# Two small pieces of the first loads move from SyncE's queue to ScalarE's

## The chip, the cores and the metric

The kernel runs on the 8 cores of one Trainium2 chip. Every core runs the same program on its own 256 of the 2048 rows, with no exchange between the cores: each gets all rows of x, its own first, and all weights. The metric is the device time in microseconds of the slowest core.

## The reference

One transformer block without a causal mask, with one head of width 256, in fp32. The layer norms have no weights.

```
x = x + layernorm(attention(layernorm(x)))        # x: 2048 x 1024
x = x + layernorm(ffn(layernorm(x)))
attention: qkv = n @ Wqkv + bqkv                   # Wqkv: 1024 x 768
           out = softmax(q k^T / 16) v @ Wo + bo   # Wo: 256 x 1024
ffn:       (silu(n @ W_gate^T) * (n @ W_up^T)) @ W_down^T    # hidden 2752
```

## The kernel before

TensorE multiplies in a reduced form of fp32, so each product of two fp32 matrices is made of three: every operand is split into a high part (a copy by ScalarE, written `..._high`) and a low part (the rest, by VectorE or GpSimd, written `..._low`), and high x high, high x low and low x high are summed in PSUM. So each matrix that arrives is first copied by ScalarE, then subtracted, and then used.

There is no scheduler. Each engine has a list of instructions written out by hand in its own function (`sp`, `pool`, `act`, `dve`, `pe`), runs it in that order and waits on semaphores. A transfer adds 16 to its semaphore when all of it has landed. All loads are issued by SyncE; ScalarE issues only one, an output at the very end.

The start of a core concerns the change. SyncE issues the two own tiles of 128 rows (`rows_raw`, tiles 0 and 1, each in a left and a right half of 512 columns, L323), then the query weights `wq_raw` in two halves of 4 x 256 columns per partition (L325), then the key weights `wkt_raw` (L327), the biases (L328), and the further rows and transposed rows of x.

VectorE takes the statistics of tile 0 by halves (L659, L661), GpSimd makes the reciprocal standard deviation (L383 to L386), and VectorE writes the normalized rows `xn_own` (L715). Then the same for tile 1. TensorE, which warms up with 32 transposes of the identity (L960), transposes the normalized rows, four blocks of 128 into each of two PSUM banks per tile (L953). ScalarE copies these columns into `xt_first` (L434, `first_columns_high`), and copies wq's halves (L438, `wq_half_high`). Its order at the start, which is not changed, is:

```
first_columns_high(0)
wq_half_high(0)
first_columns_high(1)
wq_half_high(1)
first_wkt_mean()
```

TensorE's first large products are the queries: 32 products with `wq_high` (L981), which need the copies of both tiles and of wq, and 16 with `wq_low` (L986), which GpSimd makes (L401). Then come the products of the queries with the key weights (`g_t`), for which VectorE needs the mean of wkt (L733), and the attention scores, softmax, values and the feed-forward part, whose weights come in 33 items through 8 slots.

Of the kernel before, what the change touches and what calls it, by code (L numbers as in the profile page):

```python
# [24 lines left out]
P = 128  # L25
# [8 lines left out]
BANK = 512  # L34
# [28 lines left out]
XT = PIECES * BLOCKS  # L63
POOL_PIECES = (4, 5, 7, 9, 11)
EARLY_ITEMS = 2
SHARED_ROWS = 8
FIRST_ROWS = (8, 4)

# [22 lines left out]
def transformer_block(nc, x, xt, wq, wkt, wv, wo, bqkv, bo, wffn, out):  # L91
# [5 lines left out]
    def at(name, kb, shape, dt=F32):  # L97
        return nc.alloc_sbuf_tensor_at(name, [P] + shape, dt, offset=base + int(kb * KB))
# [3 lines left out]
    rows_raw = at("rows_raw", 0, [TILES, C])  # L102
# [11 lines left out]
    wq_raw, wq_low = at("wq_raw", 64, [KC, D]), at("wq_low", 64, [KC, D], F32R)  # L114
# [84 lines left out]
    own_loaded = [[sem(f"own_loaded{t}_{h}") for h in range(HALF)] for t in range(QT)]  # L199
    x_loaded = {t: sem(f"x_loaded{t}") for t in range(QT, TILES)}  # L200
    wq_loaded = [sem(f"wq_loaded{h}") for h in range(HALF)]
# [42 lines left out]
    def cols(i, width=P):  # L244
        return slice(i * width, (i + 1) * width)

    def rows_high(t):
        return rows_high_a[:, t, :] if t < 8 else rows_high_b[:, t - 8, :]

    def piece(p):  # L250
        return slice(KP * p, KP * p + KP)

    def xt_split(part, g, columns):

        return xt_first[:, 2 * g:2 * g + 2, 1 - part, :, columns]

    def first_bank(t, g):

        return 2 * t + g if t < QT else 6 + g
# [19 lines left out]
    def wait_piece_used(engine, j):  # L279

        b, p = divmod(j, PIECES)
        if p == PIECES - 1:
            engine.wait_ge(s_ready, QT * (b + 1))
        else:
            engine.wait_ge(xt_used, (PIECES - 1) * b + p + 1)
# [6 lines left out]
    def wait_slot_free(engine, n):  # L292

        before = n - SLOTS
        if before < GU_ITEMS:
            c, which = before // 4, before % 4 // 2
            engine.wait_ge(gu_ready, 2 * group(c, QT - 1) + (1 + which if c < FULL else 2))
        else:
            engine.wait_ge(item_used, before - GU_ITEMS + 1)

    def item_cols(n):

        return 4 * 2 * REST if 4 * FULL <= n < GU_ITEMS else ITEM

    def rows_given_up(s):

        return 2 * s + 2 + (1 if 2 * s + 2 > SHARED_ROWS else 0)

    with nc.Block() as block:

        @block.sync
        def _(sp):
            def load_rows(t):
                sp.dma_start(rows_raw[:, t, :], x[cols(t), :]).then_inc(x_loaded[t], 16)

            def load_xt(j):
                if j >= RING:
                    wait_piece_used(sp, j - RING)
                sp.dma_start(xt_raw[j % RING][:], xt[j // PIECES, :, piece(j % PIECES), :]).then_inc(xt_loaded[j % RING], 16)

            for t in range(QT):
                for h in range(HALF):
                    sp.dma_start(rows_raw[:, t, cols(h, BANK)], x[cols(t), cols(h, BANK)]).then_inc(own_loaded[t][h], 16)  # L323
            for h in range(HALF):
                sp.dma_start(wq_raw[:, 4 * h:4 * h + 4, :], wq[:, 4 * h:4 * h + 4, :]).then_inc(wq_loaded[h], 16)  # L325
            for d in range(KD):
                sp.dma_start(wkt_raw[:, d, :], wkt[:, d, :]).then_inc(wkt_loaded[d], 16)  # L327
            sp.dma_start(bqkv_sb[:], bqkv[:, :, :]).then_inc(bqkv_loaded, 16)  # L328
            load_rows(2)
            load_rows(3)  # L330
            load_xt(4)
            load_xt(5)
            for t in range(4, 12):
                load_rows(t)
            for j in range(RING, XT):
                load_xt(j)
                if j - RING < 4:
                    load_rows(12 + j - RING)
            sp.wait_ge(s_ready, QT * BLOCKS)
            sp.dma_start(wv_raw[:, :, LOW, :], wv[:, :, :]).then_inc(wv_loaded, 16)  # L340
            sp.wait_ge(pt_ready, BLOCKS)
            sp.dma_start(bo_sb[:], bo[:, :]).then_inc(bo_loaded, 16)
            sp.dma_start(x_res[:], x[cols(0), :]).then_inc(res_loaded[0], 16)
            for n in range(ITEMS):
                if n == EARLY_ITEMS:
                    sp.wait_ge(pv0_done, 1)
                    sp.dma_start(wo_raw[:], wo[:, :, :]).then_inc(wo_loaded, 16)
                if n == SLOTS:
                    sp.wait_ge(nt_ready, HALF)
                    sp.dma_start(x_res[:], x[cols(1), :]).then_inc(res_loaded[1], 16)  # L350
                s = n % SLOTS
                if n < SLOTS:
                    sp.wait_ge(pv1_done, rows_given_up(s))
                else:
                    wait_slot_free(sp, n)
                if n < ITEMS - 1:
                    sp.dma_start(w_raw[s][:, 0:item_cols(n)], wffn[n, :, 0:item_cols(n)]).then_inc(item_loaded[s], 16)
                else:
                    sp.dma_start(w_raw[s][:, 0:C], wffn[n, :, 0:C]).then_inc(item_loaded[s], 16)
                    for rows in (slice(0, LAST_ROWS), slice(LAST_ROWS, P)):  # L360
                        sp.dma_start(w_raw[s][rows, C:2 * C], wffn[n, 0:LAST_ROWS, C:2 * C]).then_inc(item_loaded[s], 16)
            for q in range(QT):
                for h in range(HALF):
                    if q == QT - 1 and h == 0:
                        continue
                    sp.wait_ge(out_done if h == 0 else out_summed, q + 1)
                    sp.dma_start(out[cols(q), cols(h, BANK)], x1[q][:, cols(h, BANK)]).then_inc(out_stored, 16)
            sp.wait_ge(out_stored, 16 * QT * HALF)
# [55 lines left out]
        def _(act):  # L424
# [3 lines left out]
            def pieces_spread(bank):  # L428
                return ps[:, bank, :].rearrange("p (a k t) -> p a k t", a=2, k=2)

            def first_columns_high(i):
                for g in range(2):
                    act.wait_ge(first_ready, 2 * i + g + 1)
                    act.copy(xt_split(HIGH, g, cols(i)), pieces_spread(first_bank(i, g))).then_inc(first_high, 1)  # L434

            def wq_half_high(h):
                act.wait_ge(wq_loaded[h], 16)
                act.copy(wq_high[:, 4 * h:4 * h + 4, :], wq_raw[:, 4 * h:4 * h + 4, :]).then_inc(wq_highed, 1)  # L438

            def high_piece(j):  # L440
# [29 lines left out]
            def row_high(t):  # L470
# [5 lines left out]
                act.wait_ge(x_mean_negated, t + 1)  # L476
                act.activation(rows_high(t), rows_raw[:, t, :], ACT.Identity, bias=x_neg_mean[:, t:t + 1]).then_inc(rows_highed, 1)

            first_columns_high(0)
            wq_half_high(0)  # L480
            first_columns_high(1)
            wq_half_high(1)
            first_wkt_mean()
            for d in range(KD):
# [66 lines left out]
            def scale_output(q, h):  # L551
# [4 lines left out]
                else:  # L556
                    act.wait_ge(pv1_done, SHARED_ROWS + 1 if h == 0 else TILES + 1)
                act.activation(o_sb[q][:, cols(h, BANK)], ps[:, 4 + 2 * q + h, :], ACT.Copy, scale=inv_sum[:, q:q + 1]).then_inc(o_copied, 1)
# [19 lines left out]
            def item_high(n):  # L578
                s = n % SLOTS
                act.wait_ge(item_loaded[s], 16 * (n // SLOTS + (1 if n < ITEMS - 1 else 3)))  # L580
                act.copy(w_high[s][:, 0:item_cols(n)], w_raw[s][:, 0:item_cols(n)]).then_inc(w_highed, 1)  # L581
# [16 lines left out]

            for n in range(EARLY_ITEMS):
                item_high(n)  # L600
# [45 lines left out]
        def _(dve):  # L646
# [6 lines left out]
            def x_stats_of(t):  # L653
                if t >= QT:
                    dve.wait_ge(x_loaded[t], 16)
                for h in range(HALF):
                    if t < QT:
                        dve.wait_ge(own_loaded[t][h], 16)
                    dve.bn_stats(x_stats[:, t % (2 * TPB), h, :], rows_raw[:, t, cols(h, BANK)]).then_inc(x_stats_done, 1)  # L659
                dve.wait_ge(x_stats_done, HALF * (t + 1))  # L660
                dve.bn_aggr(x_moments[:, :, t], x_stats[:, t % (2 * TPB), :, :]).then_inc(x_moments_done, 1)  # L661
# [62 lines left out]
            x_stats_of(0)  # L724
            norm_own(0)
            x_stats_of(1)
            first_columns_low(0)
            norm_own(1)
# [136 lines left out]
            def item_low(n):  # L865
                s = n % SLOTS
                dve.wait_ge(w_highed, n + 1)
                low(w_low[s][:, 0:item_cols(n)], w_raw[s][:, 0:item_cols(n)], w_high[s][:, 0:item_cols(n)]).then_inc(w_lowed, 1)
# [22 lines left out]

            for n in range(EARLY_ITEMS):
                item_low(n)
# [421 lines left out]
```

## Time and profile before

| | us |
|---|---|
| timed runs shown | 330.04, 347.94, 347.80 (median 347.8) |
| profiled execution | 330.3 |
| span of its slowest core (core 3) | 328.5 |
| spans of all cores | 325.1 to 328.5 |
| TensorE busy on core 3 | 315.1 (96%) |
| VectorE, ScalarE, GpSimd busy | 201.2 (61%), 145.7 (44%), 37.4 (11%) |

A span runs from the first to the last instruction of a core. Times in the rows are microseconds from the start of the span, unless marked ns. PE is TensorE, PEld its weight loads, DVE VectorE, ACT ScalarE, POOL GpSimd, SP SyncE; a q behind a name (SPq, ACTq) marks the instructions that issue transfers. L12 is line 12 of the kernel before.

### The profile page before, as it was taken

What the parts mean: (1) busy time and instruction counts of PE and PEld (TensorE: products, weight loads), DVE (VectorE), ACT (ScalarE), POOL (GpSimd) and SP (SyncE); (2) the same over time, 40 slices, a digit from 0 to 9 for tenths busy, and PEclk for the clock granted to TensorE, in tenths of its full rate; (3) what the DMA queues carried; (4) which work ended last, traced back from release to release, by engine and by line L of the source; (5) the groups of instructions that cost most, each with busy time, mean ns of one, the idle gap of its engine ahead of it and who ended that gap; (6) DMA issues with size and microseconds to landing.
All of it is one profiled execution on the core that took longest, in us unless ns stands there. A gap on an engine that the chain in (4) does not pass through costs nothing.

```text
span 328.5 us, 3776 instructions; the slowest of 8 cores (325.1 to 328.5 us)
## 1 busy us (share of the span) xinstructions
PE 315.1 (96%) x1524; PEld 264.2 (80%) x1524; DVE 201.2 (61%) x255; ACT 145.7 (44%) x160; POOL 37.4 (11%) x50
## 2 busy tenths in 40 slices
PE   7599999999999999999999999999999999999991
PEld 6499888888888877878888888888888988888881
DVE  3568889979899468579605596471571688222102
ACT  1657466666664451481214673451532474310001
POOL 2514348400000001003200000000000000001001
PEclk9789999999999999999999999999999999999998
DMA  6999997303442632930029970933905976500101
GB/s 144 318 318 337 276 326 222 111 0 120 136 159 99 243 142 84 344 150 0 0 72 331 313 309 30 339 142 125 321 3 207 305 282 226 133 0 0 67 0 64
DMA packets 12161, 55.82 MB, mean 170 GB/s; under 512 B 1392, under 2 KB 2416, under 8 KB 8176
## 3 DMA queue, kind: packets, MB, share of 16 engines
q1 hardware_dynamic: 12000, 55.32, 49.9%
q8 instruction: 12, 0.20, 0.2%
q10 hardware_dynamic: 144, 0.26, 0.2%
q14 instruction: 5, 0.04, 0.0%
HBM read 54.53 MB, written 1.05 MB: 169 GB/s over the span
## 4 chain that ended last, share of the span: by engine, by line
PE 90%; DMA 3%; DVE 3%; ACT 2%; issue 1%; POOL 1%; SPq 1%; ACTq 0%
PE ps L947 27%; PE ps L949 27%; PE ps L948 27%; PE ps L953 4%; DMA wq_raw<-wq 3%; PE ps L981 2%; PE ps L1102 1%; DVE scalars L665 1%; PE ps L986 1%; PE ps L1104 1%; ACT w_high L581 1%; PE ps L1044 1%; POOL scalars L392 1%; SPq L323 1%; DVE x L849 0%
## 5 line engine op out<-in xcount | busy, mean ns | idle before, releaser
L651 DVE TENSOR_TENSOR w_low<-w_raw,w_high 128x2048 fp32r<-128x2048 f32 (+1 forms) x33 | 74.1, 2254 | 26.9 <-ACT w_high L581 26.6
L581 ACT CAST w_high<-w_raw 128x2048 fp32r<-128x2048 f32 (+1 forms) x33 | 61.8, 1886 | 46.0 <-DMA w_raw<-wffn 46.0
L947 PE MATMUL ps<-w_high,n_t 128*128 128x512 f32 (+1 forms) x176 | 69.0, 392 | 0.0
L949 PE MATMUL ps<-w_high,n_t 128*128 128x512 f32 (+1 forms) x176 | 67.8, 385 | 0.0
L948 PE MATMUL ps<-w_low,n_t 128*128 128x512 f32 (+1 forms) x176 | 67.7, 385 | 0.0
L949 PEld LDWEIGHTS ps<-w_high,n_t 128*128 128x128 f32 x176 | 33.0, 188 | 6.4
L948 PEld LDWEIGHTS ps<-w_low,n_t 128*128 128x128 f32 x176 | 33.1, 188 | 5.9
L947 PEld LDWEIGHTS ps<-w_high,n_t 128*128 128x128 f32 x176 | 33.1, 188 | 5.8
L390 POOL TENSOR_TENSOR scalars<-scalars 128x1 f32<-128x1 f32 x6 | 5.0, 836 | 250.9 <-DVE scalars L935 163.2
L947 PE MATMUL ps<-w_high,h_t 128*128 128x512 f32 x84 | 32.9, 391 | 0.0
L949 PE MATMUL ps<-w_high,h_t 128*128 128x512 f32 x84 | 32.7, 389 | 0.0
L948 PE MATMUL ps<-w_low,h_t 128*128 128x512 f32 x84 | 32.7, 389 | 0.0
L948 PE MATMUL ps<-rows_low,probs_t 128*128 128x512 f32 x64 | 25.0, 390 | 0.0
L659 DVE BATCH_NORM_STATS2 scalars<-rows_raw 128x6 f32<-128x512 f32 x32 | 20.2, 670 | 4.4 <-DMA rows_raw<-x 4.4
L595 ACT CAST h_t<-ps 128x512 fp32r<-128x512 f32 x10 | 5.8, 583 | 32.0 <-PE ps L953 32.0
L947 PE MATMUL ps<-xt_high,g_t 128*128 128x512 f32 x48 | 19.2, 401 | 0.0
L933 DVE BATCH_NORM_STATS2 scalars<-ps 128x6 f32<-128x512 f32 x4 | 2.7, 695 | 26.6 <-PE ps L1248 26.6
L949 PE MATMUL ps<-xt_high,g_t 128*128 128x512 f32 x48 | 18.7, 390 | 0.0
L948 PE MATMUL ps<-xt_low,g_t 128*128 128x512 f32 x48 | 18.7, 390 | 0.0
L949 PEld LDWEIGHTS ps<-w_high,h_t 128*128 128x128 f32 x84 | 15.8, 188 | 3.3
L948 PEld LDWEIGHTS ps<-w_low,h_t 128*128 128x128 f32 x84 | 15.8, 188 | 3.2
L947 PEld LDWEIGHTS ps<-w_high,h_t 128*128 128x128 f32 x84 | 15.8, 188 | 3.2
(155 smaller groups left out, 496.5 us busy)
## 6 DMA issues: line engine op xcount, KB each, us to landing
w_raw<-wffn SPq DMA_DIRECT2D x30, 1024.0 KB, 7.6
rows_raw<-x SPq DMA_DIRECT2D x14, 512.0 KB, 16.2
xt_raw<-xt SPq DMA_DIRECT2D x12, 512.0 KB, 6.4
w_raw<-wffn SPq DMA_DIRECT2D x2, 768.0 KB, 5.9
rows_raw<-x SPq DMA_DIRECT2D x4, 256.0 KB, 4.5
wq_raw<-wq SPq DMA_DIRECT2D x2, 512.0 KB, 9.6
wkt_raw<-wkt SPq DMA_DIRECT2D x2, 512.0 KB, 11.7
wv_raw<-wv SPq DMA_DIRECT2D x1, 1024.0 KB, 6.6
```

The costliest lines, as they stand in the source:

```text
L323: sp.dma_start(rows_raw[:, t, cols(h, BANK)], x[cols(t), cols(h, BANK)]).then_inc(own_loaded[t][h], 16)
L390: pool.tensor_tensor(norm.var_eps[:], norm.moments[:, 1:2], eps[:, 0:1], ALU.add).then_inc(norm.eps_added, 1)
L392: pool.tensor_tensor(norm.rstd[:], norm.var_eps[:], minus_half[:, 0:1], ALU.pow).then_inc(norm.rstd_done, 1)
L581: act.copy(w_high[s][:, 0:item_cols(n)], w_raw[s][:, 0:item_cols(n)]).then_inc(w_highed, 1)
L595: act.copy(h_t[c][:, HIGH, :, cols(q)], spread(2 + gi % 2, 4)).then_inc(ht_high, 1)
L651: return dve.tensor_tensor(dst, src, high.bitcast(F32), ALU.subtract)
L659: dve.bn_stats(x_stats[:, t % (2 * TPB), h, :], rows_raw[:, t, cols(h, BANK)]).then_inc(x_stats_done, 1)
L947: pe.matmul(dst, stat(HIGH), mov(HIGH), start=first, stop=False)
L948: pe.matmul(dst, stat(HIGH), mov(LOW), start=False, stop=False)
L949: return pe.matmul(dst, stat(LOW), mov(HIGH), start=False, stop=last)
L953: last = pe.transpose(ps[:, bank, cols(j)], src[:, cols(first + j)], ident[:])
L981: pe.matmul(ps[:, 4 + d, 0:OWN], wq_high[:, k, cols(d)], xt_own(part, k), start=part == HIGH and k == 0, stop=False)
```

## The change

The rows 0 to 15 of own tile 1's left half and the partitions 0 to 15 of wq's first half are left out of SyncE's transfers, which keep 112 rows each. ScalarE issues the two left-out pieces itself as its first two instructions. The two semaphores now reach 32, 16 from each queue, and those who wait for them wait for 32.

```
+LEAD = 16
...
             for t in range(QT):
                 for h in range(HALF):
-                    sp.dma_start(rows_raw[:, t, cols(h, BANK)], x[cols(t), cols(h, BANK)]).then_inc(own_loaded[t][h], 16)
+                    led = LEAD if t == 1 and h == 0 else 0
+                    sp.dma_start(rows_raw[led:P, t, cols(h, BANK)], x[t * P + led:(t + 1) * P, cols(h, BANK)]).then_inc(own_loaded[t][h], 16)
             for h in range(HALF):
-                sp.dma_start(wq_raw[:, 4 * h:4 * h + 4, :], wq[:, 4 * h:4 * h + 4, :]).then_inc(wq_loaded[h], 16)
+                led = LEAD if h == 0 else 0
+                sp.dma_start(wq_raw[led:P, 4 * h:4 * h + 4, :], wq[led:P, 4 * h:4 * h + 4, :]).then_inc(wq_loaded[h], 16)
...
             def wq_half_high(h):
-                act.wait_ge(wq_loaded[h], 16)
+                act.wait_ge(wq_loaded[h], 32 if h == 0 else 16)
...
+            act.dma_start(rows_raw[0:LEAD, 1, cols(0, BANK)], x[P:P + LEAD, cols(0, BANK)]).then_inc(own_loaded[1][0], 16)
+            act.dma_start(wq_raw[0:LEAD, 0:4, :], wq[0:LEAD, 0:4, :]).then_inc(wq_loaded[0], 16)
             first_columns_high(0)
...
                     if t < QT:
-                        dve.wait_ge(own_loaded[t][h], 16)
+                        dve.wait_ge(own_loaded[t][h], 32 if t == 1 and h == 0 else 16)
```

On SyncE the first transfers of the program stood in this order before (sizes are partitions x elements of one transfer):

```order
L311 UNCONDITIONAL_BRANCH
L323 DMA rows_raw<-x 128x512 x4
L325 DMA wq_raw<-wq 128x1024 x2
L327 DMA wkt_raw<-wkt 128x1024 x2
L328 DMA scalars<-bqkv 128x6
```

and now, with the line numbers of the changed kernel:

```order
L312 UNCONDITIONAL_BRANCH
L325 DMA rows_raw<-x 128x512 x2
L325 DMA rows_raw<-x 112x512
L325 DMA rows_raw<-x 128x512
L328 DMA wq_raw<-wq 112x1024
L328 DMA wq_raw<-wq 128x1024
L330 DMA wkt_raw<-wkt 128x1024 x2
```

The number and the order of SyncE's issues are the same; the third and the fifth carry 112 partitions.

ScalarE began before with its table load and went on with the copies of the two tiles and of wq:

```order
L423 UNCONDITIONAL_BRANCH
L434 ACT_TABLE_LOAD
L434 CAST xt_first<-ps 128x2x2x128 x2
L438 CAST wq_high<-wq_raw 128x1024
...
L454 ACTIVATE wkt_high,wkt_neg_mean<-wkt_raw 128x1024
```

and now begins with two issues:

```order
L426 UNCONDITIONAL_BRANCH
L482 DMA rows_raw<-x 16x512
L483 DMA wq_raw<-wq 16x1024
L437 ACT_TABLE_LOAD
L437 CAST xt_first<-ps 128x2x2x128 x2
L441 CAST wq_high<-wq_raw 128x1024
```

The two issues stand ahead of the table load; the rest of ScalarE's order, and that of the other engines, is the same.

## Rows read from the trace of the kernel before

**Rows 1.** All cores but core 0: span and mean granted TensorE clock.

```profile
core 1: 327.6 us, clock 0.986
core 2: 325.1 us, clock 0.993
core 3: 328.5 us, clock 0.986
core 4: 326.2 us, clock 0.993
core 5: 327.8 us, clock 0.986
core 6: 326.0 us, clock 0.997
core 7: 326.3 us, clock 0.989
```

**Rows 2.** Chain that ended last, core 3: start, length, what.

```profile
2.57 9.25 DMA wq_raw<-wq
...
11.84 1.04 ACT wq_high L438
12.88 0.98 ACT xt_first L434 x2
```

**Rows 3.** Timeline of core 3: start, length, instruction, [idle before, releaser].

```profile
0.72 1.28 ACT L434 ACT_TABLE_LOAD   x1 [0.72 <-PEq L1308]
...
5.10 0.69 DVE L659 BATCH_NORM_STATS2 scalars<-rows_raw 128x6 f32<-128x512 f32 x1 [0.49 <-DMA rows_raw<-x]
...
7.98 1.28 DVE L659 BATCH_NORM_STATS2 scalars<-rows_raw 128x6 f32<-128x512 f32 x2
8.36 1.07 ACT L434 CAST xt_first<-ps 128x512 fp32r<-128x512 f32 x2 [6.36 <-PE ps L953]
...
11.16 1.28 PE L953 MATMUL ps<-ident,xn_own 128*128 128x128 f32 x8 [2.38 <-DVE xn_own L715]
11.84 1.04 ACT L438 CAST wq_high<-wq_raw 128x1024 fp32r<-128x1024 f32 x1 [2.41 <-DMA wq_raw<-wq]
...
13.91 6.24 PE L981 MATMUL ps<-xt_first,wq_high 128*128 128x256 f32 x32 [1.47 <-ACT xt_first L434]
```

**Rows 4.** Timelines: the first two rows of core 1, the others of core 4.

```profile
10.58 1.05 ACT L438 CAST wq_high<-wq_raw 128x1024 fp32r<-128x1024 f32 x1 [1.49 <-DMA wq_raw<-wq]
...
13.00 6.38 PE L981 MATMUL ps<-xt_first,wq_high 128*128 128x256 f32 x32 [0.68 <-ACT xt_first L434]
...
12.87 4.08 PE L981 MATMUL ps<-xt_first,wq_high 128*128 128x256 f32 x32 [0.70 <-ACT xt_first L434]
...
16.68 1.29 DVE L733 BATCH_NORM_STATS2 wkt_stats<-wkt_raw 128x6 f32<-128x512 f32 x2 [3.03 <-DMA wkt_raw<-wkt]
```

**Rows 5.** Windows of core 3: stretch, busy times, then clock, transfer share, GB/s.

```profile
2.00:3.00 1.00, 1.00 (x6) 1.00 (x6) 0.00 (x0) 0.00 (x0) 0.00 (x0) 1.00 0.92 348
...
4.00:5.00 1.00, 1.00 (x7) 1.00 (x6) 0.61 (x1) 0.00 (x0) 0.00 (x0) 1.00 0.47 109
...
12.00:13.00 1.00, 0.44 (x3) 0.04 (x1) 0.00 (x0) 1.00 (x2) 0.00 (x0) 0.50 1.02 418
```

**Rows 6.** Waits of TensorE on core 3, 24 to 328 us: total, times, longest.

```profile
PE ps L953 <- DVE x_res L856: 0.6, 1, 0.6
```

**Rows 7.** ScalarE's only issue of a transfer (L643), core 3: duration in ns.

```profile
L643 ACTq DMA_DIRECT2D out<-x x1: 370/370/370, 325.4 to 325.4; - x1
```

**Rows 8.** Transfers issued at 0.72, 1.16, 2.57, 3.04 us, core 3: us to landing.

```profile
rows_raw<-x SPq DMA_DIRECT2D x1, 256.0 KB, 3.2
...
rows_raw<-x SPq DMA_DIRECT2D x1, 256.0 KB, 3.9
...
wq_raw<-wq SPq DMA_DIRECT2D x1, 512.0 KB, 9.2
...
wq_raw<-wq SPq DMA_DIRECT2D x1, 512.0 KB, 10.0
```

## The prediction

> **What bounds the kernel now.** The cores' spans come first [rows 1], since the time is that of the slowest of eight: core 3 with 328.5 us. The profiled execution took 330.3 us, so 1.8 us lie around that span, and all sums below are core spans plus 1.8. Of the three timed runs shown one took 330.04 us, as the profiled one did; the other two took 347.80 and 347.94. The profile explains only the lower level, so the sum is made there.
>
> Next comes the chain of work that ended last, on core 3 [rows 2]. The reader is to see that the start hangs on one transfer, wq's first half: issued at 2.57, landed 9.25 us later at 11.82. Behind it come ScalarE's copy of that half (L438), its two copies of own tile 1's transposed columns (L434), and then TensorE's first products with wq (L981) at 13.91.
>
> The timeline of core 3 [rows 3] tells why the copy is in the way. ScalarE works in written order, so the copies of tile 1 stand behind the wait for wq: ScalarE sat idle 2.41 us until wq landed at 11.82, although TensorE's transposes of tile 1 had begun at 11.16. They ended at 11.16 + 1.28 = 12.44. TensorE then sat idle 1.47 us more.
>
> Two other cores set this in proportion [rows 4]. On core 1 wq's first half was there for a copy at 10.58, and the products began at 13.00, after an idle time of 0.68 us: there the transposes and the two copies bound. So the late half of wq costs core 3 13.91 - 13.00 = 0.91 us and core 1 almost nothing. A second thing is in these rows: 32 products took 6.24 us on core 3 and 6.38 on core 1, but 4.08 on core 4. The windows of core 3 [rows 5] show a granted clock of 1.00 from 4 to 5 us and 0.50 (1.2 of 2.4 GHz) from 12 to 13 us, after TensorE had sat idle 2.38 us ahead of tile 1's transposes. Mean clocks in [rows 1] are 0.986 on cores 1, 3 and 5 against 0.993 on core 4. The fall costs 6.24 - 4.08 = 2.2 us on the cores that have it, and these have the three longest spans there.
>
> From there on the program is rigid. The end of L981 to the end of the span is 328.5 - 20.15 = 308.3 us on core 3 and 327.6 - 19.38 = 308.2 on core 1; after 30 us TensorE waits once on core 3, for 0.6 us [rows 6]. What the start gains or loses thus reaches the end one for one, up to a limit: core 4 finished L981 at 16.95 and still needed 326.2 - 16.95 = 309.2, as its VectorE waited 3.03 us for wkt until 16.68 [rows 4].
>
> **The change part by part.** Two transfers of SyncE's queue shrink by an eighth: 256 KB of tile 1's left half to 224, and 512 KB of wq's first half to 448. The missing 32 and 64 KB go out on ScalarE's queue. SyncE still issues eight transfers there; none of its issues disappears, and the bytes are the same.
>
> ScalarE's two issues: one issue of ScalarE took 0.37 us at the kernel's end [rows 7], so two take about 0.74 us. They stand ahead of the table load of 1.28 us, which moves from 0.72 to about 1.5 and ends near 2.8. ScalarE's first work is at 8.36 after 6.36 us idle [rows 3], so some 5.5 us of cover remain: 0.0 us. Were the cover gone, it would be 0.74.
>
> Waits: the two semaphores are waited for at 32 instead of 16, so VectorE's statistics of tile 1 (L659) and ScalarE's copy (L438) each wait for the later of two queues. No wait instruction is added. Behind VectorE's wait are tile 1's statistics, GpSimd's rstd, the second normalization and TensorE's transposes; behind ScalarE's are the copies of tile 1 and L981. ScalarE's pieces are asked for at about 0.7 and 1.2 us, beside SyncE's first two transfers, and these landed 3.2 and 3.9 us after their issue [rows 8]. The pieces should be there by 5, before SyncE's shares: 0.0 us.
>
> Own tile 0: the 96 KB (98 kB) now move beside tile 0's two halves. At the 348 GB/s of the stretch 2 to 3 us [rows 5] they take 0.28 us. Tile 0's second half may thus land at 5.1 to 5.4 instead of 5.1; the lower end is that the pieces fill stretches in which the transfer engines are not full, such as the share of 0.47 from 4 to 5 us. I take the upper end, since 2 to 3 us is full (0.92). VectorE goes on to tile 1's statistics at 7.98 without waiting on core 3 [rows 3], so the delay reaches the transposes: they end at 12.72 instead of 12.44. On core 3 this costs nothing, because the first copy of L434 follows the wq copy at 12.88. On core 1, where the transposes bound, it costs up to 0.28: 327.6 becomes 327.9, still under core 3.
>
> wq's first half on core 3: the bytes ahead of it and in it are unchanged in sum. If ScalarE's pieces use gaps, SyncE's queue has 96 KB less to move before wq is complete, which is 0.28 us earlier at that rate; if the pieces only displace others, the gain is 0.0. Bounds from the rows: 1.24 us earlier (core 1's copy began at 10.58, core 3's at 11.84), and 1.2 us later (the second half, issued at 3.04, landed 10.0 us later at 13.04 [rows 8]). I take 0.1 us, nearer the case of displaced bytes.
>
> The Trainium skill bears on this (page "DMA: Bandwidth & Descriptors", section "Issuing engines are not separate DMA queues"): transfers issued from several engines run on the same 16 engines and interleave, and only issue time is saved. By that rule the term is 0.0 and the time 330.3; by the share of 0.47 it is 0.28 and the time 330.0.
>
> Sum: 330.3 + 0.0 (issues) + 0.0 (waits) + 0.0 (tile 0, hidden on core 3) - 0.1 (wq) = **330.2 us**.
>
> **The rivals.** First, wq comes in time on core 3. Against it: the bytes ahead are the same. For it: only the slowest core counts, the wait is 2.41 us there and 1.49 on core 1 [rows 3, 4], and a second queue may simply get turns. Then core 3 loses its 0.91 us and another core is the slowest, core 5 with 327.8 [rows 1]: 329.6 us. If the clock's fall also stayed away on the slow cores, core 4's 326.2 would be the level: 328.0 us. For that TensorE's gap of 2.38 us must shrink, and the path through tile 0 speaks against it.
>
> Second, and slower: wq's first half comes later, because its semaphore now needs both shares, and SyncE's share has 112 rows, a form that no row shows. Any landing after 11.82 on core 3 goes one for one to L981 and the end. Its price is bounded by the second half's landing, 13.04 - 11.82 = 1.2 us: 331.5 us. For it speaks that the transfers up to 9 us are slow and uneven, so a worse order hurts; against it, that nothing is added to the bytes. The skill (same page, "Why a DMA increments its semaphore by 16 and not by 1") says that the engines used are the largest number up to 16 that divides the rows; 112 and 16 rows would thus keep all 16, and no run here shows it yet.
>
> Third, the edit does nothing at all, as all bytes of both transfers still pass the same engines: 330.3 us. It cannot be told from the forecast in time, only in landings, so it shares the forecast's chance.
>
> **How the numbers follow.** Forecast with the third rival 0.6 (329.7 to 330.9); wq in time 0.22 (329.6 down to 328.0); wq late 0.18 (up to 331.5). A measurement of this kernel can tell about 2%, or 6.6 us, from no change, and every case lies inside it: same 0.95; 0.02 for faster and 0.03 for slower are left for what no row shows. For the change the range is 328.0 to 331.5. Two of the three runs shown stand at 347.8 and 347.9, though, on something the edit doesn't touch, and a time of the changed kernel may be taken there; 347.94 plus the upper term of 1.2 gives 349.1. The range therefore goes from 328.0 to 349.1.
>
> **What would show it.** In the profile after: ScalarE's two issues near 0.7 us and the table load ending before 3; its pieces landing by 5; tile 0's second statistics up to 0.3 us later; tile 1's transposes on core 3 ending up to 0.3 later; ScalarE's wait for wq on the slowest core still 1.5 to 2.5 us; some cores, above all those with the longest gap ahead of tile 1's transposes, at clock 0.50 after 11 us; and 308.2 us from the end of L981 to the end of the span. I am wrong if ScalarE's pieces land last, if no core's clock falls, if the wait for wq is gone, or if TensorE finds a new wait after 30 us.

## The result and the profile after

The changed kernel took 332.8 us (median of four, 332.49 to 332.95) against 330.04 before: a ratio of 1.0074 [1.0050, 1.0098]. The 330.04 is a single timed run beside the profiled one of 330.3, as the three others of before on that chip stood at 347.8 to 348.1 with one die disturbed and are left out; before's medians on the four chips of the experiments, without such runs, were 330.2 to 330.6. The change is slower by some 2.5 us, or 0.7%; 330.2 us was forecast. The profiled execution took 332.93 us, 1.9 us of it around the span of the slowest core, which is now core 2.

The spans and mean granted clocks of all cores, which answer to [rows 1]:

```profile
core 0: 330.5 us, clock 0.980
core 1: 328.5 us, clock 0.985
core 2: 331.0 us, clock 0.981
core 3: 328.3 us, clock 0.985
core 4: 330.8 us, clock 0.981
core 5: 327.2 us, clock 0.991
core 6: 327.4 us, clock 0.990
core 7: 330.5 us, clock 0.981
```

Core 3, on which the prediction worked, ended as before. But cores 0, 2, 4 and 7 are now at 330.5 to 331.0, where they were at 325.1 to 326.3, and their mean clock is lower. Which cores are late differs between executions: in the other three timed ones of the changed kernel the slowest was core 4, core 7 and core 5. The chain that ended last, on core 2 (start, length, what), answers to [rows 2]:

```profile
0.72 0.40 SPq L325
...
1.18 6.16 DMA rows_raw<-x
...
7.37 0.70 DVE scalars L664
...
10.33 1.21 DVE scalars L664 x2
...
13.44 1.98 PE ps L958 x8
```

It no longer hangs on wq. It begins with tile 0's right half, asked for at 1.18 and landed 6.16 us later, where on core 3 before it was 3.9 us [rows 8]. The timeline of core 2 (start, length, instruction, idle before it and what ended that) answers to [rows 3]:

```profile
0.72 0.42 ACTq L482 DMA_DIRECT2D rows_raw<-x  x1
...
1.16 0.45 ACTq L483 DMA_DIRECT2D wq_raw<-wq  x1
...
1.64 1.28 ACT L437 ACT_TABLE_LOAD   x1 [1.64 <-PEq L1313]
...
7.37 0.69 DVE L664 BATCH_NORM_STATS2 scalars<-rows_raw 128x6 f32<-128x512 f32 x1 [1.06 <-DMA rows_raw<-x]
...
9.93 1.12 PE L958 MATMUL ps<-ident,xn_own 128*128 128x128 f32 x8 [3.23 <-DVE xn_own L720]
...
10.25 1.28 DVE L664 BATCH_NORM_STATS2 scalars<-rows_raw 128x6 f32<-128x512 f32 x2
...
11.58 1.06 ACT L441 CAST wq_high<-wq_raw 128x1024 fp32r<-128x1024 f32 x1
...
13.44 1.97 PE L958 MATMUL ps<-ident,xn_own 128*128 128x128 f32 x8 [2.39 <-DVE xn_own L720]
...
16.08 6.53 PE L986 MATMUL ps<-xt_first,wq_high 128*128 128x256 f32 x32 [0.68 <-ACT xt_first L437]
```

VectorE waits for tile 0's right half until 7.37. The copy of wq (L441) has no wait in its brackets any more: ScalarE finds wq there. TensorE's transposes of tile 1 begin at 13.44 and take 1.97 us instead of 1.28, since the clock is already low, as the windows of core 2 show (the last three columns are granted clock, transfer share, GB/s):

```profile
1.00:2.00 1.00, 0.48 (x2) 0.48 (x3) 0.00 (x0) 0.36 (x1) 0.30 (x2) 1.00 0.00 0
2.00:3.00 1.00, 1.00 (x6) 1.00 (x6) 0.00 (x0) 0.92 (x1) 0.00 (x0) 1.00 0.20 66
4.00:5.00 1.00, 1.00 (x8) 1.00 (x7) 0.00 (x0) 0.00 (x0) 0.00 (x0) 1.00 0.34 82
12.00:13.00 1.00, 0.00 (x0) 0.00 (x0) 1.00 (x3) 0.64 (x1) 0.92 (x4) 0.50 1.05 401
20.00:21.00 1.00, 1.00 (x7) 1.00 (x6) 0.60 (x1) 0.24 (x1) 0.00 (x0) 0.50 1.01 291
```

From 2 to 3 us core 2 moved 66 GB/s, where core 3 before moved 348 [rows 5] and core 2 itself 264. Its transfer engines were busy for a share of 0.20 only, since its first transfers had hardly begun: from 1 to 2 us it moved nothing. The same stretches of core 3 after show that this is not the same on every core:

```profile
1.00:2.00 1.00, 0.49 (x3) 0.49 (x4) 0.00 (x0) 0.36 (x1) 0.29 (x2) 1.00 0.16 45
2.00:3.00 1.00, 1.00 (x6) 1.00 (x6) 0.00 (x0) 0.93 (x1) 0.00 (x0) 1.00 0.71 205
4.00:5.00 1.00, 1.00 (x9) 1.00 (x8) 0.53 (x1) 0.00 (x0) 0.00 (x0) 1.00 1.28 217
```

Three landings on core 2 (KB, then us from issue to landing) answer to [rows 8]: ScalarE's two pieces, and wq's first half from SyncE, issued at 2.58.

```profile
rows_raw<-x ACTq DMA_DIRECT2D x1, 32.0 KB, 3.6
...
wq_raw<-wq ACTq DMA_DIRECT2D x1, 64.0 KB, 5.7
...
wq_raw<-wq SPq DMA_DIRECT2D x1, 448.0 KB, 8.3
```

ScalarE's pieces landed at 4.3 and 6.9, both ahead of tile 0's right half at 7.34. So 96 KB that nobody needed before 10 us went through while tile 0 waited.

**Where the 2.5 us are.** From core 3 before [rows 3] to core 2 after, in the order of the chain: tile 1's transposes begin at 13.44 instead of 11.16 (+2.28, and tile 0's right half came 7.37 - 5.10 = 2.27 later, so it passed one for one); they take 1.97 instead of 1.28 (+0.69); TensorE then waits 0.68 instead of 1.47 (-0.79, since the copies are no longer held up by wq, which on core 2 landed at 10.9, ahead of the later transposes); the 32 products take 6.53 instead of 6.24 (+0.29). The sum is 2.47 us, and the spans differ by 331.0 - 328.5 = 2.5.

### The profile page after: what moved, and what is told of

Same layout as the page of the kernel before. It is cut to its first block, busy times and chain, and to the rows that moved or that the text cites. A ratio compares the mean times of both kernels' runs of the same rounds, so it can differ in the third digit from the quotient of the medians.

```text
span 331.0 us, 3778 instructions; the slowest of 8 cores (327.2 to 331.0 us)
## 1 busy us (share of the span) xinstructions
PE 315.6 (95%) x1524; PEld 264.9 (80%) x1524; DVE 201.3 (61%) x255; ACT 145.5 (44%) x160; POOL 36.9 (11%) x50
## 3 DMA queue, kind: packets, MB, share of 16 engines
HBM read 54.53 MB, written 1.05 MB: 168 GB/s over the span
## 4 chain that ended last, share of the span: by engine, by line
PE 90%; DVE 4%; DMA 2%; ACT 1%; POOL 1%; issue 1%; SPq 0%; ACTq 0%; POOLq 0%
PE ps L952 27%; PE ps L954 26%; PE ps L953 26%; PE ps L958 5%; PE ps L986 2%; DMA rows_raw<-x 2%; PE ps L1107 1%; DVE scalars L670 1%; PE ps L991 1%; DVE scalars L664 1%; PE ps L1109 1%; ACT w_high L586 1%; PE ps L1049 1%; POOL scalars L395 1%; DVE xn_own L720 0%
```

## The experiments

Three theories stood against each other. **A**: ScalarE's pieces are the first reads of memory that nobody has touched, and these are slow and block. **B**: the pieces' bytes go ahead of tile 0, because they are asked for before it is complete, and cost far more there than their 0.28 us. **C**: a second queue, or transfers of 112 rows, are slow by themselves.

The table has one row for each run that follows: the mean over the eight cores, each read from its timeline, of the start of the statistics of tile 0's right half, of those of tile 1's right half, and of the first products with wq, in us; then the time against before on the same chip. Four profiles with before's loads up to tile 0 gave 4.42 to 4.66 in the first column and two with the change's 6.56 and 6.59, so some 0.2 is noise there. VectorE takes the right half behind the left one, so the first column is a start of work and not a landing.

| kernel | tile 0 | tile 1 | products | ratio |
|---|---|---|---|---|
| before | 4.57 | 8.33 | 13.02 | 1 |
| after: 32 + 64 KB | 6.59 | 10.07 | 15.09 | 1.0074 [1.0050, 1.0098] |
| tile 1's piece alone | 5.62 | 9.09 | 13.79 | 1.0021 [1.0004, 1.0037] |
| wq's piece alone | 5.45 | 9.36 | 14.18 | 1.0026 [1.0008, 1.0045] |
| pieces of tile 0 instead | 4.94 | 8.76 | 13.43 | 0.9995 [0.9980, 1.0011] |
| pieces after tile 0 | 4.58 | 12.82 | 18.05 | 1.0171 [1.0133, 1.0210] |
| 96 KB of tile 0's own rows, spare | 6.08 | 9.55 | 14.54 | 1.0063 [1.0049, 1.0078] |
| 4 KB of the pieces' memory, spare | 5.06 | 8.63 | 13.36 | 1.0014 [1.0000, 1.0029] |
| tile 0's right half from ScalarE | 5.58 | 9.04 | 13.69 | 1.0056 [1.0039, 1.0072] |
| before with filler | 4.66 | 8.56 | 13.01 | 0.9986 [0.9971, 1.0002] |
| after with filler | 6.56 | 10.04 | 14.57 | 1.0003 [0.9989, 1.0017] |
| pieces at 1.49 us | 4.54 | 9.48 | 14.41 | 1.0046 [1.0031, 1.0060] |
| SyncE begins 0.77 later | 5.32 | 9.18 | 13.93 | 1.0029 [1.0016, 1.0043] |
| both pieces from SyncE | 6.65 | 10.13 | 15.10 | 1.0085 [1.0069, 1.0102] |
| 4 KB spare, from SyncE | 6.17 | 9.64 | 14.39 | 1.0045 [1.0030, 1.0060] |
| 32 rows instead of 16 | 7.16 | 10.64 | 15.87 | 1.0112 [1.0092, 1.0132] |
| pieces at 2.45 us | 4.60 | 8.90 | 13.46 | 1.0022 [1.0010, 1.0034] |
| before, filler in both gaps | 4.42 | 8.48 | 12.98 | 0.9968 [0.9952, 0.9984] |

**One piece alone.** The change with only tile 1's piece on ScalarE (`led` stays 0 for wq), and with only wq's:

```
-            act.dma_start(wq_raw[0:LEAD, 0:4, :], wq[0:LEAD, 0:4, :])...
```

> The changed kernel with only the piece of own tile 1 on ScalarE's queue (32 KB); wq's first half is whole again on SyncE's. Measure: when own tile 0's right half lands, 3.96 to 5.08 us on the eight cores before (mean 4.5), 5.51 to 7.77 after the change (mean 6.6). Theory A, new regions: the first reads of memory that nobody has read yet (tile 1's rows, wq) take about 1.2 us instead of 0.1 to 0.2 and hold up tile 0's packets behind them on the same transfer engine; here one of two such regions is left, so landing 5.0 to 5.8 and a ratio of 1.002 to 1.005 to the kernel before. Theory B, bytes: delay in proportion to the bytes ahead, a third of it, landing near 5.2, ratio 1.002. Theory C, the second queue itself or the transfer of 112 rows slows the start: nearly all of the delay, landing over 6.0, ratio 1.006.

```
-            act.dma_start(rows_raw[0:LEAD, 1, cols(0, BANK)], x[P:P + LEAD, cols(0, BANK)])...
```

> The changed kernel with only the piece of wq on ScalarE's queue (64 KB); tile 1 is whole again on SyncE's. Theory A: wq is the colder region of the two (its 4 KB packets took up to 1.2 us in the trace after the change), so most of the delay, tile 0's right half at 5.5 to 6.5, ratio 1.004 to 1.007. Theory B: two thirds of the delay, landing near 5.9, ratio 1.005. Theory C: nearly all, over 6.0, ratio 1.006.

Tile 0 came 1.05 and 0.88 us later; together 1.93, nearly the whole change's 2.02. Each piece costs, but twice the bytes did not cost twice as much. Taken together, that fits none of the three theories as they had been priced.

**Pieces of tile 0 itself.** From before: the same sizes, the same queue and a transfer of 112 rows, but the bytes are tile 0's own, so that nothing goes ahead of it that it doesn't need.

```
+            act.dma_start(rows_raw[0:16, 0, cols(0, BANK)], x[0:16, cols(0, BANK)]).then_inc(own_loaded[0][0], 16)
+            act.dma_start(rows_raw[0:32, 0, cols(1, BANK)], x[0:32, cols(1, BANK)]).then_inc(own_loaded[0][1], 16)
```

> The kernel before, with ScalarE's queue asking for parts of own tile 0 itself: 16 rows of its left half and 32 rows of its right half (96 KB, as many bytes as in the change), left out of SyncE's transfers. The same second queue and the same first issues, but nothing else is put ahead of tile 0. Theories A and B: no delay, tile 0's right half at about 4.5 (4.0 to 5.0), ratio 0.998 to 1.001. Theory C: the delay stays, landing over 6.0, ratio 1.006.

The time is that of before, and tile 0 comes 0.37 us later, little more than the noise. C explains no more than this part.

**The pieces after tile 0.** From after:

```
+            act.wait_ge(own_loaded[0][1], 16)
             act.dma_start(rows_raw[0:LEAD, 1, cols(0, BANK)], ...
```

> The changed kernel, in which ScalarE waits until own tile 0's right half has landed before it issues the two pieces. All three theories: tile 0's right half lands as before (4.0 to 5.1), TensorE's first product begins near 13.0. A and B: time as before, ratio 0.997 to 1.002, wq's first half complete at 10 to 11. If instead the ratio stays at 1.007, the delay of tile 0 is not what the change costs, but the later completion of the two split transfers.

Tile 0 was as early as before (4.58), but the time was the worst of all, against every expectation. ScalarE's issues on core 3, then three landings there (us from issue):

```profile
4.02 0.39 ACTq L483 DMA_DIRECT2D rows_raw<-x  x1
4.43 1.45 ACTq L484 DMA_DIRECT2D wq_raw<-wq  x1
```

```profile
wq_raw<-wq SPq DMA_DIRECT2D x1, 512.0 KB, 9.6
...
wq_raw<-wq SPq DMA_DIRECT2D x1, 448.0 KB, 7.6
...
rows_raw<-x ACTq DMA_DIRECT2D x1, 32.0 KB, 7.9
```

The 32 KB asked for at 4.02 landed at 11.9, behind wq's 448 KB, which SyncE had asked for at 2.57 and which landed at 10.2, but ahead of wq's second half, asked for at 3.04 and landed at 12.7. Tile 1 and all behind it waited for these 32 KB. So a second queue gave only a little of an early turn here. The Trainium skill (page "DMA: Bandwidth & Descriptors", section "Queues, rings and completion order") says that an engine takes turns between the queues that have work for it, a packet at a time; by that the piece would be expected ahead of wq's 448 KB. This run agrees in part only, as the piece passed wq's second half and not the first, and the measurement decides for this stage.

**New memory or bytes.** From before, with nothing left out of SyncE's transfers, ScalarE loads something spare into memory that is used only later: either 96 KB of tile 0's own rows, which SyncE reads anyway, or 4 KB from where the change's pieces lie.

```
+            act.dma_start(rstd_rows[0:16, 1024:1536], x[0:16, 0:512]).then_inc(scratch_loaded, 16)
+            act.dma_start(rstd_rows[0:16, 0:1024], x[16:32, :]).then_inc(scratch_loaded, 16)
```

> The kernel before, with all its transfers whole, and two extra transfers as ScalarE's first instructions: 16 rows x 2 KB and 16 rows x 4 KB of own tile 0, which SyncE's first transfers read too, into memory that is not used until later. As many bytes (96 KB), as many packets and the same queue as in the change, but no new region of memory. Theory A (the first read of a new region holds up tile 0): tile 0's right half at 4.8 to 5.2 us (before: mean 4.5; after: 6.6), ratio to the kernel before 0.999 to 1.002. Theory B (bytes ahead of tile 0): 6.0 to 6.6, ratio 1.005 to 1.008.

```
+            act.dma_start(rstd_rows[0:16, 1024:1056], x[P:P + 16, 0:32]).then_inc(scratch_loaded, 16)
+            act.dma_start(rstd_rows[0:16, 0:32], wq[0:16, 0, 0:32]).then_inc(scratch_loaded, 16)
```

> The kernel before, with all its transfers whole, and two extra transfers as ScalarE's first instructions of 16 x 128 bytes each (4 KB in all, a twenty-fourth of the change's pieces), from own tile 1's rows and from wq, into memory that is not used until later. Theory A: nearly the whole delay, tile 0's right half at 5.5 to 6.6 us, ratio 1.003 to 1.007. Theory B: no delay, 4.5, ratio 0.999 to 1.001.

The slowest core of the first, and of the second:

```profile
6.90 0.69 DVE L663 BATCH_NORM_STATS2 scalars<-rows_raw 128x6 f32<-128x512 f32 x1 [0.88 <-DMA rows_raw<-x]
```

```profile
4.78 1.34 DVE L663 BATCH_NORM_STATS2 scalars<-rows_raw 128x6 f32<-128x512 f32 x2 [4.78 <-DMA rows_raw<-x]
```

96 KB without any new memory cost 1.51 us at tile 0, three quarters of the change's 2.02; a few KB of new memory cost 0.49. A falls as the main cause: two more transfers with their 96 KB make three quarters of the delay without it. If the 0.49 is the price of two transfers of any size, the bytes themselves make about half of the 2.02; the remaining 0.5 may be new memory or the wq piece's other shape, which these runs don't part.

**Half of tile 0 from ScalarE.** From before, to see whether two queues can bring tile 0 earlier:

```
+                    if t == 0 and h == 1:
+                        continue
...
+            act.dma_start(rows_raw[:, 0, cols(1, BANK)], x[cols(0), cols(1, BANK)]).then_inc(own_loaded[0][1], 16)
```

> The kernel before, with own tile 0's whole right half issued by ScalarE as its first instruction and left out of SyncE's list, so that all of SyncE's later transfers are issued 0.45 us earlier. If the two queues are served in the order of issue and issue counts: tile 0's right half at 4.1 to 4.5 us (before 4.5), tile 1's halves 0.3 earlier, ratio 0.997 to 0.9995. If the transfers themselves set the pace, no change: ratio 0.9995 to 1.001.

I had hoped for a gain. Both halves land together, on cores 1, 2, 5 and 6 at 4.0 to 4.3, on 0, 3, 4 and 7 at 5.5 to 6.3. The right half lands 0.6 us later than before in the mean, and its statistics start 1.0 later, as the left half's come first. A queue of its own brought tile 0 no earlier, and later on four cores.

**Filler in TensorE's gap.** Twelve transposes of the identity, whose result nobody reads, behind tile 0's transposes, in before and in the changed kernel:

```
+                if i == 0:
+                    for j in range(12):
+                        pe.transpose(ps[:, 7, cols(j % 4)], ident[:], ident[:])
```

> The kernel before, with 12 more transposes of the identity on TensorE between the transposes of own tile 0 and those of own tile 1, where it sat idle 2.4 us; nothing else is changed. If the fall of the granted clock after that idle time costs what the prediction said (2.2 us on the cores that have it, which are the slowest): no core at 0.50 before 300 us, the 32 first products take 4.1 us on all cores, spans 325 to 326.5 us, ratio 0.992 to 0.995. If the fall does not come from the idle time: ratio 0.999 to 1.001, and the products take 6.2 us on some cores as before.

> The changed kernel with 12 transposes of the identity on TensorE between the transposes of own tile 0 and those of tile 1, as in the filler run. It parts the delay of tile 0 from the clock. If the change's 0.74% is the late tile 0 (about 2.1 us in the mean, 2.3 to 3.3 on the slowest core) and a longer stretch at clock 0.50 after it (10.2 us instead of 6.8 on four cores), the filler takes back the clock's part only: first products begin near 15 us on the slowest core, take 4.1 to 5.6 us, ratio to the kernel before 1.000 to 1.004. If the clock is all of it: 0.995 to 0.999. If the clock is none of it: 1.006 to 1.008.

The slowest core of before with filler, then of the change with filler:

```profile
13.42 5.59 PE L984 MATMUL ps<-xt_first,wq_high 128*128 128x256 f32 x32 [0.94 <-ACT xt_first L434]
```

```profile
7.50 0.69 DVE L664 BATCH_NORM_STATS2 scalars<-rows_raw 128x6 f32<-128x512 f32 x1 [0.93 <-DMA rows_raw<-x]
...
15.75 4.09 PE L989 MATMUL ps<-xt_first,wq_high 128*128 128x256 f32 x32 [0.73 <-ACT xt_first L437]
```

In the changed kernel the filler kept most of the clock: up to 30 us it is at 0.50 for 3.4 us on four cores and not at all on the others, and the 32 products take 4.09 us on seven cores. The loss is made good to 1.0003 although tile 0 is as late as without filler (6.56). In before it gave 0.14%, less than I had expected. Two cores, 4 and 6, still fell to 0.50; and core 7, which did not, ended at 327.6 all the same, as after the products it had to wait 0.49 us for further rows of x and the way from there to the end took 310.2 us instead of 308.2. The change costs 1.0003 / 0.9986 = 1.0017 under filler, with intervals that allow anything from nothing to 0.4%. That is 0.6 us, less than the 1.6 by which the products begin later (14.57 against 13.01), since before with filler waits for later loads.

**The pieces a little later.** From after, issued at 1.49 (behind a wait for the identity) and at 2.45 (behind TensorE's third warm-up transpose), so that only SyncE's first two transfers, or all four of its rows, are asked for earlier:

```
+            act.wait_ge(ident_ready, 1)
             act.dma_start(rows_raw[0:LEAD, 1, cols(0, BANK)], ...
```

> The changed kernel, in which ScalarE issues the same two pieces some 0.8 us later: it waits for the identity matrix (ready at about 1.5 us), so that both are issued after SyncE's second transfer (1.16 us), own tile 0's right half. Theory B with the queues served in the order of issue: the same bytes now stand behind tile 0 instead of ahead of it, so tile 0's right half lands at 4.3 to 5.0 us (before 4.5, after the change 6.6) and the ratio is 0.999 to 1.002. If a second queue takes its turns packet by packet whatever the order of issue: 5.5 to 6.6 and ratio 1.004 to 1.008.

```
+            act.wait_ge(warmed, 1)
             act.dma_start(rows_raw[0:LEAD, 1, cols(0, BANK)], ...
```

> The changed kernel, in which ScalarE waits for the third of TensorE's warm-up transposes (about 2.2 us), so that the piece of tile 1 is issued just after SyncE's transfer of tile 1's right half (2.10 us) and the piece of wq after that of wq's first half (2.57). Order of issue alone then says: tile 0's right half 4.5, tile 1's right half about 8.3 as before, but the left half complete only with the piece behind it, at about 8.3 (before 7.3): TensorE's first products 0.3 to 0.7 us later than before (13.0), ratio 1.001 to 1.003. If the two extra transfers cost more than their place: ratio 1.004 or more.

Core 3 with the pieces at 1.49:

```profile
1.49 0.43 ACTq L483 DMA_DIRECT2D rows_raw<-x  x1
...
4.32 1.36 DVE L665 BATCH_NORM_STATS2 scalars<-rows_raw 128x6 f32<-128x512 f32 x2 [4.32 <-DMA rows_raw<-x]
...
8.91 0.69 DVE L665 BATCH_NORM_STATS2 scalars<-rows_raw 128x6 f32<-128x512 f32 x1 [0.36 <-DMA rows_raw<-x]
```

and with the pieces at 2.45:

```profile
2.45 0.45 ACTq L484 DMA_DIRECT2D rows_raw<-x  x1
...
9.09 1.51 DVE L666 BATCH_NORM_STATS2 scalars<-rows_raw 128x6 f32<-128x512 f32 x2 [1.88 <-DMA rows_raw<-x]
```

This is the plainest of the tests. In both tile 0 is back at 4.54 and 4.60: 0.8 us later in the issue undo the whole 2.0 us. But at 1.0046 the first of the two is still slower than before, where 0.999 to 1.002 had been expected. The cost moves to tile 1, which is what the pieces now stand ahead of (9.48 against 8.33), or which waits for its piece (8.90).

**One queue.** Both pieces issued by SyncE, tile 1's ahead of tile 0's left half and wq's ahead of the right half, none by ScalarE; then 4 KB of spare loads in the same two places; and before with SyncE's first issue merely 0.77 us later:

```
+                    if t == 0:
+                        if h == 0:
+                            sp.dma_start(rows_raw[0:LEAD, 1, cols(0, BANK)], ...
+                        else:
+                            sp.dma_start(wq_raw[0:LEAD, 0:4, :], wq[0:LEAD, 0:4, :])...
```

> The changed kernel with both pieces issued by SyncE itself, the one of tile 1 ahead of tile 0's left half and the one of wq ahead of its right half: the same bytes in the same order as in the change, but one queue, and SyncE's later issues come 0.45 and 0.9 us later. Theory B: delay as in the change plus up to 0.9 us of issues, tile 0's right half at 6.0 to 7.5 us, ratio 1.006 to 1.011. If the second queue is a necessary part of the cost, only the issues count: 5.3 to 5.6 us, ratio 1.002 to 1.004, as in the run in which SyncE starts late.

```
+                            sp.dma_start(rstd_rows[0:16, 1024:1056], x[P:P + 16, 0:32])...
...
+                            sp.dma_start(rstd_rows[0:16, 0:32], wq[0:16, 0, 0:32])...
```

> The control to the run with one queue: the kernel before, all its transfers whole, and SyncE issues two extra transfers of 16 x 128 bytes (4 KB in all) at the places where that run issues the pieces, so that the issues come late by the same 0.45 and 0.9 us. If the bytes of the pieces are the cost: own tile 0's right half at 5.2 to 5.7 us (one queue with the pieces: 6.65, SyncE late by 0.8 us: 5.3), ratio 1.002 to 1.004. If two more transfers ahead cost as much whatever their size: 6.3 to 7.0, ratio 1.007 to 1.010.

```
+            sp.wait_ge(ident_ready, 1)
             for t in range(QT):
```

> The kernel before, with SyncE waiting for the identity matrix (about 1.5 us) ahead of its first transfer: all loads are issued 0.8 us later, none is added and there is no second queue. If the slow stage (100 to 250 GB/s from about 4 to 9 us before) follows the bytes moved, everything only shifts: tile 0's right half at 5.0 to 5.8 us on all cores, ratio 1.002 to 1.003. If it starts at a fixed time, near 4 us, whatever has been moved: tile 0's right half is caught in it, 6 to 7.5 us on at least one core of each neighbouring pair, ratio 1.005 to 1.008, as in the change.

Tile 0 at 6.65, 6.17 and 5.32. No second queue is needed for the loss. But the parts differ from the change's: of the 2.08 us on one queue about 0.75 is the later issue (5.32 - 4.57), 0.85 two more transfers of 2 KB each (I had expected 6.17 to be 5.2 to 5.7), and 0.48 the bytes. With ScalarE issuing, two small transfers cost 0.49 and the rest of the pieces a further 1.5. The small transfers read the pieces' memory in both runs, so that part may belong to A.

**Twice the rows.** `LEAD = 32`:

> The changed kernel with 32 rows instead of 16 in both pieces (64 and 128 KB, 192 KB in all). If bytes ahead of tile 0 cost what the runs so far suggest (0.4 us for the second queue and 1.3 to 1.6 us per 96 KB): tile 0's right half at 7.6 to 8.3 us in the mean, ratio 1.010 to 1.015. If the cost is one of the number of transfers: 6.6 as with 16 rows, ratio 1.007.

The slowest core, 5:

```profile
8.67 0.69 DVE L664 BATCH_NORM_STATS2 scalars<-rows_raw 128x6 f32<-128x512 f32 x1 [0.61 <-DMA rows_raw<-x]
...
17.69 6.49 PE L986 MATMUL ps<-xt_first,wq_high 128*128 128x256 f32 x32 [0.68 <-ACT xt_first L437]
```

Tile 0 is 2.59 us later than before, less than the 3.0 to 3.7 that the expectation comes to, and the time 1.0112. More bytes ahead of tile 0 cost more, less than in proportion: 4, 32, 64, 96 and 192 KB gave 0.49, 1.05, 0.88, 2.02 and 2.59 us.

**A version that beats both.** Before, with the twelve transposes behind tile 0's and four behind tile 1's:

```
+                for j in range(12 if i == 0 else 4):
+                    pe.transpose(ps[:, 7, cols(j % 4)], ident[:], ident[:])
```

> The kernel before with 12 transposes of the identity after tile 0's transposes and 4 after tile 1's, ahead of the first products with wq. With one filler two of eight cores still fell to 0.50 for 3.4 us, and the wait for wkt took back part of the rest. If the second gap causes those two: no core at 0.50 before 300 us, products 4.1 us on all, ratio 0.994 to 0.998, faster than both kernels. If the wait for wkt sets the floor at 326.5 to 327.6 us of span: ratio 0.997 to 0.999.

Core 3:

```profile
12.97 4.09 PE L983 MATMUL ps<-xt_first,wq_high 128*128 128x256 f32 x32 [0.27 <-ACT xt_first L434]
...
19.50 1.09 PE L953 MATMUL ps<-ident,rows_raw 128*128 128x128 f32 x8 [0.52 <-DMA rows_raw<-x]
```

It took 329.06 us, 0.9968 [0.9952, 0.9984] of before. One core, 0, still fell to 0.50. What core 3 gains at the clock it gives back in part: TensorE now waits 0.52 us for further rows of x until 19.50, and its way from the end of the 32 products to the end is 309.7 us instead of 308.3. On core 2 the chain that ended last goes through wkt instead, landed at 16.35.

## Why the prediction was wrong

**Tile 0's own term failed, by its size.** "0.28 us" at the full 348 GB/s of one second, "hidden on core 3". Measured: 2.02 us in the mean, on cores 1, 3, 5 and 6 at 5.5 to 5.8 and on 0, 2, 4 and 7 at 7.3 to 7.8, where all had been at 4.0 to 5.1. The mechanism named (96 KB beside tile 0) is B, and the runs bear it out: the cost goes when the pieces are issued 0.8 us later, stays when SyncE issues them, and comes back with other bytes. The price per byte was wrong: it took the 348 GB/s of one full second for the whole way. The row of 4 to 5 us in [rows 5], 109 GB/s, was the nearer one, but by it too the estimate is only 0.9 us. Windows up to the landing of tile 0's right half, on core 3 before and on core 2 after, show what the sum left out:

```profile
0.00:5.08 5.08, 3.56 (x17) 3.57 (x18) 0.69 (x1) 1.28 (x1) 0.76 (x8) 1.00 0.45 128
```

```profile
0.00:7.34 7.34, 5.18 (x32) 4.94 (x32) 0.69 (x1) 1.28 (x1) 0.77 (x8) 1.00 0.59 148
```

At 128 GB/s before, some 0.65 MB had begun to move, of which tile 0 is 0.52. At 148 GB/s after, it was 1.09 MB, of which tile 0 and the pieces are 0.62. So nearly 0.5 MB of what was asked for later was on its way before tile 0's last bytes had landed, where it had been 0.13, and the sum had nothing for that. Why it came so is not shown.

**"Hidden on core 3" failed too, and the span hid it.** There the delay was 0.55 us, and tile 1's transposes took 0.69 longer:

```profile
11.71 1.97 PE L958 MATMUL ps<-ident,xn_own 128*128 128x128 f32 x8 [2.39 <-DVE xn_own L720]
...
14.35 5.73 PE L986 MATMUL ps<-xt_first,wq_high 128*128 128x256 f32 x32 [0.68 <-ACT xt_first L437]
```

The products began at 14.35 instead of 13.91, bound by the transposes and no longer by wq. The span stayed only because they took 5.73 us instead of 6.24. The prediction followed the slowest core of before and its neighbour core 1; the loss came on four cores that had 2.2 to 3.4 us to spare, and on which tile 1's transposes bound the products, not wq.

**The clock's term was missing.** A later tile 0 leaves TensorE idle longer before its transposes (3.23 us on core 2, against 0.69 on core 3 before, ahead of tile 0's), and the granted clock was 0.50 for longer: 10.2 us on cores 0, 2, 4 and 7, against 6.8 on cores 1, 3 and 5 before. In the kernel before, cores 0, 2 and 4 did not fall until the last 5 us of the span, and their products took 4.1 us. That the idle time is the reason is borne out by the filler, with which three of the late cores were at 0.50 for 3.4 us and the fourth not at all until the end. On core 2 tile 1's transposes took 1.97 us and the products 6.53, together 0.98 more than on core 3 before. The prediction took the fall as given where it stood, and did not ask what a delay would do to it.

**wq's term** was about nothing and no longer mattered. SyncE's share landed between 10.0 and 11.3, at 10.6 in the mean, as the whole first half had before (9.1 to 11.8, mean 10.6): its bytes were displaced, not sooner. On core 3 it came 1.8 us earlier, but that is one core of one execution. ScalarE's wait for wq is gone on six cores, since tile 1 is later. That was named as a sign of being wrong, and it was. The slower rival was not this case: it priced a late wq, at most 331.5 us. The measured 332.8 lies above the range given for the change, 328.0 to 331.5; it lies below 349.1 only through the term for a disturbed die, which had no part in it: that the wide range still covers it is luck. The rule that the prediction quotes from the Trainium skill (page "DMA: Bandwidth & Descriptors", section "Issuing engines are not separate DMA queues") agrees with the trace: the bytes on ScalarE's queue were paid for on SyncE's, wq came no earlier in the mean, and tile 0 came 2.02 us later.

**What held.** The time stayed within 2% of before, which had been given 0.95. ScalarE's issues took 0.42 and 0.45 us against 0.37 [rows 7], the table load ended at 2.92, and no work of ScalarE waited for them. The waits at 32 cost nothing. ScalarE's row piece landed by 4.7, but wq's only at 5.1 to 7.3, not "by 5". From the end of the 32 products to the end of the span it was 308.2 to 308.4 us on all cores, and TensorE's one wait after 24 us on core 2 is that of [rows 6]:

```profile
PE ps L958 <- DVE x_res L861: 0.6, 1, 0.6
```

**What stays open**: why the stretch from about 3 to 9 us moves so little (159 to 280 GB/s in the mean on the eight cores before, and no less after, 218 to 237), and why in the changed kernel one core of each of the pairs 0 and 1, 2 and 3, 4 and 5, 6 and 7 comes 1.8 us later than the other at tile 0. The late one is the one that begins later: cores 0, 2, 4 and 7 moved nothing from 1 to 2 us, the others 29 to 45 GB/s. With the change and filler the late ones were 0, 3, 4 and 6, and again these four moved nothing then and the others 18 to 47. In before cores 1, 4 and 7 began so, and were only 0.7 to 0.9 us behind their neighbours. So a small lag within a pair was there already, and the pieces made it larger. Starting SyncE 0.77 us later shifted tile 0 by 0.75 in the mean, so the stretch is not at a fixed time. No run set the lag by design, so contention within pairs is only a guess.

## What to carry to other kernels

At the start of this kernel, what was asked for ahead of the first needed transfer cost far more than its bytes at the best rate seen: 2.0 us instead of 0.28. An idle issuing engine is therefore no reason to ask early for what is needed late: 0.8 us later the same pieces cost the first tile nothing, though the next one something. Follow an added delay on every core, above all on those where no other wait hides it, and into the clock of the engine that it leaves idle.

## What the runs showed of the hardware

Two spare transfers of 4 KB together, ahead of the first loads, delayed them by 0.49 us from ScalarE and by 0.85 beyond the later issue from SyncE. Pieces issued on a second queue did not land strictly in the order of issue across both queues: issued at 4.02, one landed behind a transfer issued at 2.57 and ahead of one issued at 3.04. Half of tile 0, asked for by ScalarE at 0.73, came later on four cores than from SyncE at 1.16. Sixteen transposes of the identity, which compute nothing, were worth 0.3%.
